# Second-layer queries and keys stored by halves, first two pairs' maxima moved into the layer-0 pass

**Trace summary.** One profiled execution on the slowest core, in us unless ns is written; L12 is line 12 of the kernel. 1 busy time (PEld: TensorE's weight loads), 2 busy tenths in 40 slices (PEclk: granted clock), 3 DMA queues, 4 the chain that ended last, 5 costly groups with the idle time before them and its releaser, 6 DMA issues. The chain is left out here.

```text
span 3071.8 us, 53530 instructions
## 1 busy us (share of the span) xinstructions
PE 2870.7 (93%) x18384; PEld 2055.7 (67%) x18384; DVE 1963.7 (64%) x6275; ACT 1481.2 (48%) x3132; POOL 958.7 (31%) x1700
## 2 busy tenths in 40 slices
PE   6999899989999899999999999999999989999877
PEld 4666676667766677666776667766676666766654
DVE  5666656675586656766666766677566676565654
ACT  2554344564445644455445564445544564445443
POOL 1233232432333313333233332333223332333231
PEclk7999999999999999999999999999999999999989
DMA  3111001000110010100111001110011000110000
GB/s 122 33 33 31 27 26 34 23 19 23 44 33 19 24 37 26 32 24 19 37 32 33 17 26 31 39 31 14 27 39 33 26 19 22 33 32 18 12 9 29
DMA packets 58702, 91.44 MB, mean 30 GB/s; under 512 B 19905, under 2 KB 32705, under 8 KB 58177
## 3 DMA queue, kind: packets, MB, share of 16 engines
q1 hardware_dynamic: 58432, 88.01, 9.9%
HBM read 81.68 MB, written 5.24 MB: 28 GB/s over the span
## 5 line engine op out<-in xcount | busy, mean ns | idle before, releaser
L1838 ACT ACTIVATE PR<-work 128x512 f32<-128x512 f32 (+1 forms) x1088 | 640.1, 599 | 709.4 <-PE work L1163 607.7
L1437 DVE CUSTOM_DVE_ANT_0 work<-work,KEEPB 128x128 f32<-128x128 f32 (+3 forms) x1536 | 665.4, 476 | 89.3 <-PE work L1127 87.5
L1953 POOL TENSOR_SCALAR_AFFINE_SELECT PR<-PR 128x256 f32<-128x256 f32 (+1 forms) x960 | 353.5, 373 | 889.9 <-ACT PR L1838 885.6
L1127 PE MATMUL work<-BIG 96*128 96x448 f32 (+8 forms) x1664 | 455.2, 366 | 24.3 <-DVE NMX L1437 12.6
L1161 PE MATMUL work<-BIG 99*128 99x512 f32 (+4 forms) x1152 | 420.5, 365 | 11.8 <-DVE BIG L1418 5.6
L1942 POOL TENSOR_TENSOR TOK<-AB 128x256 f32<-128x256 f32 (+1 forms) x320 | 219.5, 686 | 616.6 <-DVE AB L1399 552.3
L1197 PE MATMUL outs<-PR,ONES 128*32 128x512 f32 (+4 forms) x2304 | 405.7, 459 | 0.0
L1418 DVE TENSOR_TENSOR BIG<-work,BIG 96x512 fp32r<-96x512 f32 (+1 forms) x320 | 191.5, 604 | 312.5 <-ACT BIG L1723 312.2
L1162 PE MATMUL work<-BIG 96*128 96x512 f32 (+4 forms) x1152 | 382.8, 332 | 0.0
L1163 PE MATMUL work<-BIG 96*128 96x512 f32 (+4 forms) x1152 | 380.8, 331 | 0.0
L1127 PEld LDWEIGHTS work<-BIG 96*128 96x128 f32 (+1 forms) x1664 | 280.6, 200 | 148.9 <-issue 63.6
(11 more groups left out here) (178 smaller groups left out, 4578.8 us busy)
## 6 DMA issues: line engine op xcount, KB each, us to landing
NRM<-park SPq DMA_DIRECT2D x112, 192.0 KB, 3.1
WKW<-w_kw_dram SPq DMA_DIRECT2D x64, 256.0 KB, 2.7
WSEL<-w_sel_dram SPq DMA_DIRECT2D x64, 256.0 KB, 3.0
R<-park SPq DMA_DIRECT2D x72, 64.0 KB, 2.1
HN<-x_dram SPq DMA_DIRECT2D x8, 512.0 KB, 4.9
X<-x_dram SPq DMA_DIRECT2D x8, 512.0 KB, 4.0
out_dram<-X SPq DMA_DIRECT2D x7, 512.0 KB, 3.3
R<-park SPq DMA_DIRECT2D x16, 192.0 KB, 3.0
```

The source lines that it names most:

```text
L1127: last = mm(ps[:, col:col + n], q, k, start=(i_mm == 0), stop=(i_mm == len(u["mm"]) - 1))
L1437: last = v.tensor_tensor_reduce(ps[:, lo:hi], ps[:, lo:hi], KEEPB[:, T - (hi - lo):T], -1.0, -NEG, ALU.add, ALU.min, dst)
L1838: a.activation(PR[0:rows, j % NP, :], ps[0:rows, :], ACT.Exp).then_inc(exp_ready, 1)
L1953: gp.affine_select(blocks, blocks, [[0, len(cols)], [1, P]], ALU.is_ge, 0.0, base=0, channel_multiplier=-1).then_inc(exp_masked, 1)
```

**Old kernel.**

- median of 3 runs: 3073.7 us (3070.7 to 3074.98)
- profiled execution's own time: 3073.55 us
- its span in the profile: 3071.8 us
- mean granted TensorE clock: 0.971
- TensorE matmul (PE) busy: 2870.7 us, 93%
- TensorE weight load (PEld) busy: 2055.7 us, 67%
- VectorE (DVE) busy: 1963.7 us, 64%
- ScalarE (ACT) busy: 1481.2 us, 48%
- GpSimd (POOL) busy: 958.7 us, 31%

**Task.**

```python
x = x + _L0_attn_ref(_layernorm(x), ...)   # three branches: causal, 64 selected keys, causal; head size 96
x = x + _L0_ffn_ref(_layernorm(x), W_fc, W_proj)
x = x + _L1_attn_ref(_layernorm(x), W_qkv, W_o)      # head size 16
x = x + _L1_ffn_ref(_layernorm(x), weight)
...
# second attention
q, k, v = (qkv[0], qkv[1], qkv[2])
q = _rope(q, positions)
k = _rope(k, positions)
scores = jnp.einsum('bhqd,bhkd->bhqk', q, k) / jnp.sqrt(jnp.float32(dk))
scores = jnp.where(causal[None, None, :, :], scores, -jnp.inf)
attn = jax.nn.softmax(scores, axis=-1)
out = jnp.einsum('bhqk,bhkd->bhqd', attn, v)
```

**Patch.** Layer 1's queries and keys lie in two groups: pairs 0 to 3 in the region of BIG of the even pairs of layer 0, pairs 4 to 7 in the region of the odd ones. The stacks have half the heads each and lie in AB and TOK, the buffers of layer 0's query and key pieces. Each of the four token tiles goes through stacking, transposition and copying in two half steps; ScalarE copies the queries of both halves out, VectorE the keys of both. For sequences whose layer-1 pass is preceded by a layer-0 pass, the maxima of pairs 0 and 1 stand beside layer 0's last pair (steps next_max, next_mt). The pieces of the next layer-0 pass may be written from the middle of the layer-1 pass on. The one-hot table of the ranking moves to TOK for all sequences but the first, and many planned positions of other steps are set anew (not shown).

```diff
--- before.py
+++ after.py
@@ -186,8 +186,8 @@
...
-         dict(odd=3.2, pv=3.12, recip=2.71, scale=5.16, last_recip=2.0, last_scale=4.22, max=-0.18, max_gap=1.03, mt=2.45, piece=32.73, gap=1.08, piece_tr=1.44, kr=37.93, val=-0.0)]
+         dict(odd=3.2, lead=-5.97, lead_odd=4.55, lead_gap=0.82, lead_mt=1.76, pv=3.12, recip=1.78, scale=5.9, last_recip=0.26, last_scale=4.05, max=-0.18, max_gap=1.03, mt=2.45, piece=32.75, gap=1.06, piece_tr=1.93, kr=38.38, val=-0.11)]
...
@@ -273,16 +273,20 @@
-HEADS = [[("clear", 0, 95.15), ("clear", 1, 98.91), ("stack", 0, 95.93), ("stack", 1, 99.62), ("heads", 0, 100.34),
-          ("heads", 1, 102.08), ("stack", 2, 100.75), ("heads", 2, 103.59), ("stack", 3, 103.37),
-          ("heads", 3, 106.68), ("v", 0, 104.08), ("v", 1, 115.6)],
-         [("clear", 0, -18.43), ("clear", 1, -17.89), ("stack", 0, -18.16), ("stack", 1, -17.22),
-          ("heads", 0, -16.91), ("heads", 1, -16.0), ("stack", 2, -15.23), ("heads", 2, -13.57),
-          ("stack", 3, -14.9), ("heads", 3, -12.06), ("v", 0, -14.64), ("v", 1, -14.54)]]
+HEADS = [[("clear", 0, 79.53), ("clear", 1, 80.26), ("stack", 0, 0, 79.59), ("stack", 1, 0, 82.62),
+          ("heads", 0, 0, 83.62), ("stack", 2, 0, 85.15), ("heads", 1, 0, 85.66), ("stack", 3, 0, 85.9),
+          ("heads", 2, 0, 86.03), ("stack", 0, 1, 86.92), ("heads", 3, 0, 88.26), ("stack", 1, 1, 88.63),
+          ("heads", 0, 1, 96.28), ("stack", 2, 1, 96.31), ("heads", 1, 1, 97.02), ("stack", 3, 1, 97.25),
+          ("heads", 2, 1, 99.3), ("heads", 3, 1, 101.95), ("v", 0, 102.5), ("v", 1, 105.86)],
+         [("clear", 0, -20.42), ("clear", 1, -18.71), ("stack", 0, 0, -17.26), ("stack", 1, 0, -17.22),
+          ("heads", 0, 0, -16.75), ("stack", 2, 0, -16.53), ("heads", 1, 0, -16.02), ("stack", 3, 0, -15.77),
+          ("heads", 2, 0, -14.81), ("stack", 0, 1, -14.71), ("heads", 3, 0, -13.54), ("stack", 1, 1, -11.26),
+          ("v", 0, -11.28), ("v", 1, -11.06), ("heads", 0, 1, -8.29), ("stack", 2, 1, -7.43),
+          ("heads", 1, 1, -5.18), ("stack", 3, 1, -5.01), ("heads", 2, 1, -4.05), ("heads", 3, 1, 2.4)]]
...
@@ -339,6 +343,8 @@
             for a in COMPLETE.get(k, []):
                 output(t, p, a, a == A2)
+        if layer and p < 2 and s < B - 1:
+            continue
         b = n * (p - 1) if layer == 0 else 2 * n * (p // 2 - 1) + o["odd"] * (p % 2)
         if layer == 0:
             if p:
...
@@ -347,6 +353,16 @@
             at.append((b + o["max"] + o["max_gap"] * i, ("max", p, i)))
         t = b + o["max"] + o["max_gap"] * (len(MAX_UNITS[layer]) - 1) + o["mt"]
         at += [(t, ("mt", p)), (t + 0.4, ("mt_out", p))]
+
+    if layer == 0 and s:
+
+        lead = AFTER[1]
+        for p in range(2):
+            t = n * NPAIR + lead["lead"] + lead["lead_odd"] * p
+            for i in range(len(MAX_UNITS[1])):
+                at.append((t + lead["lead_gap"] * i, ("next_max", p, i, s - 1)))
+            t += lead["lead_gap"] * (len(MAX_UNITS[1]) - 1) + lead["lead_mt"]
+            at += [(t, ("next_mt", p, s - 1)), (t + 0.4, ("next_mt_out", p, s - 1))]
     def add(table, seq):
         at.extend((x[-1], (x[0], seq) + x[1:-1]) for x in table)
...
@@ -372,7 +388,7 @@
         at.append((o["kr"], ("kr", s, 1)))
     if layer == 1:
         if s < B - 2:
-            prepare(o["piece"], n * NPAIR - 1.9, NPAIR * (s + 2), o)
+            prepare(o["piece"], n * NPAIR // 2 + 0.1, NPAIR * (s + 2), o)
             at.append((o["kr"], ("kr", s + 2, 0)))
         if s < B - 1:
             add(PROJ[0], s + 1)
...
@@ -596,8 +614,8 @@
             QW.append([BIG[:, o + 2048 * n:o + 2048 * n + 2048].rearrange("p (s k) -> p s k", s=4) for n in range(2)])
             K1.append([BIG[:, o + 4096 + 1152 * n:o + 4096 + 1152 * n + 1152].rearrange("p (h k) -> p h k", h=2)
                        for n in range(2)])
-        QZ = BIG[:, 0:8192].rearrange("p (g h k) -> p g h k", g=NPAIR, h=2)
-        KB = BIG[:, 8192:12288].rearrange("p (g k) -> p g k", g=NPAIR)
+        GROUPS = [BIG[:, o:o + 6144].rearrange("p (g n k) -> p g n k", g=4, n=3) for o in (0, 6400)]
+        QZ, KB = [z[:, :, 0:2, :] for z in GROUPS], [z[:, :, 2, :] for z in GROUPS]
         VV = sb("VV", [P, 3, NT, 2, 64])
         VS = sb("VS", [KEEP, 3, 64])
         TOK = sb("TOK", [P, 4, HG, D0])
@@ -606,8 +624,9 @@
         R2 = sb("R2", [P, NF // 2, 512])
         OT = sb("OT", [P, NG, T])
-        STACKS = [[PR[:, o:o + 2, :].rearrange("p n k -> p (n k)").rearrange("p (h s d) -> p h s d", h=H, s=4)
-                   for o in (4 * n, 4 * n + 2)] for n in range(2)]
+        TOKENS = TOK[:, :, :, :].rearrange("p a h d -> p (a h d)")
+        STACKS = [[x.rearrange("p (h s d) -> p h s d", h=H // 2, s=4) for x in z] for z in
+                  ((AB[:, 0, :], AB[:, 1, :]), (TOKENS[:, 0:512], TOKENS[:, 512:1024]))]
         NRM = sb("NRM", [P, 4096])
         OE = NRM[:, 2048:3584].rearrange("p (a k) -> p a k", a=3)
...
@@ -1271,14 +1292,13 @@
                                   WQKV[:, c, 2 * C:3 * C], start=(c == 0), stop=(c == NC - 1))
                 last.then_inc(done, 1)
-            def transpose_heads(n, t):
-
-                pe.wait_ge(stacked, 2 * (NT * n + t + 1))
-                for k in range(4):
-                    ps, done = take(("heads", n, t, k), W)
+            def transpose_heads(n, t, half):
+
+                pe.wait_ge(stacked, 2 * (2 * NT * n + NT * half + t + 1))
+                for k in range(2):
+                    ps, done = take(("heads", n, t, half, k), W)
                     for g in range(4):
-                        h = 2 * (4 * (k % 2) + g)
-                        src = STACKS[t % 2][k // 2][:, h:h + 2, :, :].rearrange("p h s d -> p (h s d)")
+                        src = STACKS[t % 2][k][:, 2 * g:2 * g + 2, :, :].rearrange("p h s d -> p (h s d)")
                         last = nc.tensor.transpose(ps[:, g * P:(g + 1) * P], src, ID[:, :])
                     last.then_inc(done, 1)
...
@@ -1658,17 +1684,10 @@
                 read_work(one, use)
                 read_work(two, use)
-            def heads_out(n, t):
-
-                for k in (1, 3):
-                    use = ("heads", n, t, k)
-                    ps = full(dve, use, WORK)[:, :].rearrange("p (g k) -> p g k", g=4)
-                    if k == 1:
-                        for h in range(2):
-                            read_work(v.tensor_scalar(QZ[:, 4:8, h, t * P:(t + 1) * P], ps, HEAD[:, h:h + 1], None,
-                                                      ALU.mult), use)
-                    else:
-                        read_work(v.tensor_copy(KB[:, 4 * (k - 2):4 * (k - 1), t * P:(t + 1) * P], ps), use)
+            def keys_out(n, t, half):
+                use = ("heads", n, t, half, 1)
+                ps = full(dve, use, WORK)[:, :].rearrange("p (g k) -> p g k", g=4)
+                read_work(v.tensor_copy(KB[half][:, :, t * P:(t + 1) * P], ps), use)
             def tail(x):
...
@@ -1852,27 +1871,25 @@
                     act.wait_ge(squared, NF * n + f - 1)
                 read_work(a.activation(HIDDEN[:, f % 2, :], ps[:, :], ACT.Relu), use)
-            def stack_high(n, t):
+            def stack_high(n, t, half):
                 act.wait_ge(roped1, NT * n + t + 1)
-                if t < 2:
+                if half == 0 and t < 2:
                     act.wait_ge(stack_cleared, 2 * n + t + 1)
                 else:
-                    for k in range(4):
-                        full(act, ("heads", n, t - 2, k), WORK)
-                q = ROPED1[:, t, 0:H, :].unsqueeze(2).broadcast_to([P, H, 2, D1])
-                k = ROPED1[:, t, H:2 * H, :].unsqueeze(2).broadcast_to([P, H, 2, D1])
+                    earlier = NT * half + t - 2
+                    full(act, ("heads", n, earlier % NT, earlier // NT, 1), WORK)
+                h = H // 2
+                q, k = (ROPED1[:, t, o + h * half:o + h * (half + 1), :].unsqueeze(2).broadcast_to([P, h, 2, D1])
+                        for o in (0, H))
                 copy(STACKS[t % 2][0][:, :, 0:4:3, :].bitcast(F32R), q).then_inc(stacked_hi, 1)
                 copy(STACKS[t % 2][1][:, :, 0:2, :].bitcast(F32R), k).then_inc(stacked_hi, 1)
-            def queries_out(n, t):
-                use = ("heads", n, t, 0)
+            def queries_out(n, t, half):
+                use = ("heads", n, t, half, 0)
                 ps = full(act, use, WORK)[:, :].rearrange("p (g k) -> p g k", g=4)
                 for h in range(2):
-                    read_work(a.activation(QZ[:, 0:4, h, t * P:(t + 1) * P], ps, ACT.Copy, scale=HEAD[:, h:h + 1]), use)
-                use = ("heads", n, t, 2)
-                ps = full(act, use, WORK)[:, :].rearrange("p (g k) -> p g k", g=4)
-                read_work(copy(KB[:, 0:4, t * P:(t + 1) * P], ps), use)
+                    read_work(a.activation(QZ[half][:, :, h, t * P:(t + 1) * P], ps, ACT.Copy, scale=HEAD[:, h:h + 1]), use)
             def attention(layer, s):
```

(78 more changed lines are left out.)

5 lines of the change are left out of this document (2 added, 3 removed), and 4 rows, old and new, of the table MID_A.

**Outcome.** Run time went down by 1.5%.

The changed kernel took 3027.97 us (median of 4 runs, 3020.58 to 3031.57) against 3072.2 us for the kernel before on the same chips: ratio 0.9849, 95% interval 0.9836 to 0.9861, 44 us less. A second series gave 3027.97 us against 3074.91 us, ratio 0.9847 (0.9832 to 0.9861). The forecast was 3040 us with a range of 3010 to 3066 us.

A forecast was written before the change was run, and what follows sets the result against it. The prediction took TensorE, busy 93% of the span, to set the time. Crossing idle up to 41 us, clock up to 20 and returns up to 15 made 76 us; it took 34 us, giving 3040 us, range 3010 to 3066.

The forecast's parts named there:

- What bounds the kernel: Whole kernel: TensorE sets the time, busy 93% of the span; what counts is where it idles or runs at a lower clock.
- 5.9 us of idle time per crossing: Handover from layer 0 to layer 1: most of TensorE's 5.9 us idle should go at 7 crossings, up to 41 us.
- The clock term: Windows behind the idle stretch: granted clock 0.84 and 0.89 there, 2.9 us more per crossing, up to 20 us.
- The return: Where the next layer-0 pass is prepared: earlier room gives back part of 2.55 us idle, 6 times, up to 15 us.
- VectorE beside the last pair: Beside layer 0's last pair: VectorE has 11.4 us of work for 8.8 us, with 5 banks to buffer it.
- the strongest way to a slower kernel: Last pair: crowded VectorE and ScalarE hold banks, 2.6 us overrun stalls TensorE at 7 crossings, 3092 us; slower 0.09.
- The discount: Whole kernel: less than half of the 76 us of possible gains was taken, 34 us, giving 3040 us.
- a ceiling of 76 us: Whole kernel: most the gains could reach, from crossing idle up to 41, clock up to 20, returns up to 15 us.

**Why the prediction was right, and where its sizes were off.**

The forecast was faster, 3040 us; the kernel went from 3072.2 to 3027.97 us. The main cause is the one it named: in the kernel before, the maxima of layer 1's pairs 0 and 1 stood alone between the two passes, paced by VectorE. The change sets pair 0's beside the scores of layer 0's last pair and spreads pair 1's among other work of TensorE in the crossing, the stretch between the passes. With only these maxima put back, the kernel took 3059.72 us, 31.8 us more: the crossing grew by 6.2 us and the last pair shrank by 2.2 us, 4.0 us at each of six crossings and 7.7 us at the seventh. This holds for positions of the other steps that were fitted to the moved maxima; with the moves kept and these positions put back, 40.3 us were lost. So move and fit are both needed, and neither number is the share of one of them.

1. **What bounds the kernel.** The forecast said that TensorE sets the time and that most of its 5.9 us of idle time per crossing would go. The crossing fell from 26.6 to 15.1 us, its idle part from 5.9 to 1.3 us. That step held. The last pair took over more work for 6.1 us, of which 21.90 - 20.49 = 1.4 us is idle, so the net at a crossing is 5.4 us: 3.3 us of idle and 2.1 us of busy time. Of the busy time up to 1.1 us is clock (0.96 over 26.60 us before, 1.00 after).

2. **The clock term was mis-sized.** The forecast counted 2.9 us of lost clock per crossing, up to 20 us in all. With the idle time filled by 35 empty transposes per crossing and nothing moved, the granted clock rose from 0.96 to 1.00 in crossing and layer-1 pass, to TensorE's full 2.4 GHz, and the kernel took 3068.69 us instead of 3073.72: 5.0 us, or 0.7 us per crossing. In the kernel before, part of the halved clock fell on the stretch in which VectorE read the maxima one after another; and in the layer-1 pass, where the rest of it fell, TensorE's idle time grew from 4.1 to 5.1 us at full clock, while the pass became only 0.4 us shorter. The Trainium skill, TensorE: Matmul & The Clock Gate, section Terms, gives the penalty of a halved clock as the throttled time times (1 - K/N), that is its half. By that rule and the clocks of the kernel before (0.96 over 26.60 and 56.50 us) an estimate is 3.3 us a crossing; the runs show 0.7 to 1.0 us of it, and the measurement decides. Where TensorE was the one in demand, the rule agrees better: with the other steps' positions put back, the clock was 0.93 over the 25.6 us of the last pair, an estimate of 1.8 us, and TensorE's busy time there was 22.13 - 20.49 = 1.6 us longer; its idle time was 2.1 us longer, and both make the 3.7 us by which the pair grew. What a halved clock would cost in the changed kernel's crossing, with the maxima moved, is open: no run halved it there alone.

3. **The return.** The forecast gave up to 15 us for the return to layer 0, from earlier room in BIG and 2.55 us of idle TensorE per return. The 20 us that it read this idle time from lie almost wholly in the layer-1 pass, whose last scores end at 687.3 us. Returns fell by 9.9 us in sum, and in the shown one only 0.3 of the 2.0 us is idle time; the rest came with a clock of 0.93 instead of 0.87. With the early room alone taken back the kernel took 3034.74 us, 6.8 us more, as part of what the return gains is only moved into it from the layer-1 pass.

4. **VectorE beside the last pair.** The forecast took an overrun, 11.4 us of VectorE work in 8.8 us, as the strongest way to a slower kernel, 3092 us. Both sizes were off: these 8.8 us are the end of the last pair and the products behind it, while its scores take 15.8 us, and not all maxima went there. In the changed kernel VectorE is busy 16.41 of the 21.9 us of the last pair and TensorE waits 0.9 us on it once per pass. But the danger was real, and on ScalarE: with the moves kept and the other steps at their old positions, the kernel took 3068.26 us, only 6.7 us under the kernel before. There ScalarE works without a gap and reaches a bank late in each of 6 passes, so that TensorE waits 2.13 us instead of 0.51 us. The last pairs hold 24 of the 44.5 us between the two traces, returns and layer-1 passes most of the rest. The forecast had no term for the re-set positions; 40 us hang on them.

5. **The discount.** The forecast took less than half of a ceiling of 76 us, 34 us, and named no reason for this share; 44 us came. That it came so near is partly luck: the clock part of the ceiling (20 us) was worth 5 in the old order, and the positions, worth 40 us, had no term. In the traces the span shrank by 53.4 us, while the idle time fell by 43.0 - 8.3 = 34.7 us in the crossings and rose by 60.8 - 49.2 = 11.6 us in the layer-0 passes. TensorE's busy time fell by 24.4 us with the same matmuls. A higher clock (0.984 instead of 0.971) and closer packing can both do this, and how it divides between them isn't shown. As an estimate of the second: score matmuls of 0.40 us start 0.23 us apart in a full stretch (1707.38 and 1707.61 us in the kernel before), so one that is last before a wait shows 0.17 us more as busy.

The parts don't add up, and they can't: the moves with the old positions gave 6.7 us, the new positions and the half steps without the moved maxima 14.0 us, all together 44 to 47 us. The new positions in the order of before, without any move, weren't tried. What the half steps beside the last pair are worth by themselves is bounded but not isolated: with the maxima back and all half steps behind the last pair the kernel took 3104.47 us, 44.8 us more than with some of them beside it, with a spacing that was not tuned.

**What to carry to other kernels.**

Work that stands alone between two stages and is paced by a slower engine is cheapest among other work of the busiest engine: put back alone, it lengthened the crossing here by 6.2 us and relieved the stretch before it by only 2.2 us, though TensorE had no idle time there in the kernel before. This holds as long as the pacing engine has room. Splitting a buffer so that this becomes possible can itself cost (the kernel took 30.8 us more than before when the half steps stood behind the last pair, with an unfitted spacing), and a static order must be fitted again around the moved work (40 us here): judge such a change only with the order fitted. Before counting a low clock as lost time, see whether TensorE is what that stretch waits for.

**What the runs showed of the hardware.**

- A halved clock behind an idle stretch cost 0.7 us per crossing where the rows (0.96 over 26.6 and 56.5 us) suggest 3.3 us: TensorE was waiting for VectorE in part of it, and waited 1.0 us more in the layer-1 pass once the clock was full.
- The longest wait need not be the one behind which the clock falls. With the other steps' positions put back, TensorE waited 2.13 us and then worked without idle time for 9.3 us at a clock of 1.00; it read 0.78 over the 7.8 us behind that, in which TensorE first waited 1.08 and 0.26 us. In the changed kernel, with single waits of 0.90 us in the last pair and 1.1 us in the crossing, it stayed at 1.00.
- TensorE transposes of a 128x128 identity put into waits cost next to nothing: 35 of them per crossing took its idle time from 5.9 to 1.9 us and left the crossing 0.6 us shorter.
